# The halo row's value product on VectorE, the norms' inverse roots on GpSimd: one change to a two-layer kernel on eight cores

### What is the reference?

```python
def _layernorm(x, axis=-1, eps=1e-5):
    m = jnp.mean(x, axis=axis, keepdims=True)
    v = jnp.var(x, axis=axis, keepdims=True)
    return (x - m) / jnp.sqrt(v + eps)
...
def _L0_attn_ref(inputs, key_param_tokens, value_param_tokens):
    scores = jnp.einsum('bld,sd->bls', inputs, key_param_tokens)
    g = jax.nn.gelu(scores, approximate=False)
    l2 = jnp.linalg.norm(g, axis=-1, keepdims=True)
    w = g / l2 * jnp.sqrt(jnp.asarray(g.shape[-1], g.dtype))
    return jnp.einsum('bls,sv->blv', w, value_param_tokens)
...
    x_prev = jnp.concatenate([jnp.zeros((B, 1, C), x.dtype), x[:, :-1, :]], axis=1)
    xr = mu_r * x + (1.0 - mu_r) * x_prev
    xk = mu_k * x + (1.0 - mu_k) * x_prev
    r = jax.nn.sigmoid(jnp.einsum('btc,dc->btd', xr, W_r))
    k = jnp.einsum('btc,dc->btd', xk, W_k)
    k_act = jnp.square(jax.nn.relu(k))
    out = r * jnp.einsum('btc,dc->btd', k_act, W_v)
...
x = x + _layernorm(_L0_attn_ref(_layernorm(x, axis=-1), L0_attn_key_param_tokens, L0_attn_value_param_tokens), axis=-1)
x = x + _layernorm(_L0_ffn_ref(_layernorm(x, axis=-1), L0_ffn_W_r, L0_ffn_W_k, L0_ffn_W_v, L0_ffn_mu_r, L0_ffn_mu_k), axis=-1)
```

### What was edited?

The halo row keeps its score columns in chunk 1, but its value tile there is gone. VectorE copies the row's g (one number per key) aside as `hg`, and in the value tiles of chunks 1 to 4 multiplies each of the 32 blocks of values by it and adds it into `hsum`, nine blocks a chunk (five in the first tile, two in each other). At the end of chunk 4 `hsum` is split into two bf16 halves, and four matmuls with a matrix of ones add it over the partitions into all rows of a tile, which then takes the way of the others. The inverse roots of all norms but those of the first four tiles move from VectorE, seven or eight small operations, to GpSimd, a power and a product; VectorE leaves the variance behind. The other lines of the diff renumber tiles and declare the semaphores.

```diff
 TILES = [4, 3, 3, 3, 3, 4, 4, 4, 4]
 HALO = 1
+HV = 4
 NCH = len(TILES)
 FIRST = [sum(TILES[:c]) for c in range(NCH)]
-NT = [n + (c == HALO) for c, n in enumerate(TILES)]
+N1 = [n + (c == HALO) for c, n in enumerate(TILES)]
+B1 = [sum(N1[:c]) for c in range(NCH)]
+NT = [n + (c == HV) for c, n in enumerate(TILES)]
 BASE = [sum(NT[:c]) for c in range(NCH)]
 NTALL = sum(NT)
 COLS = [128 * n + 2 * (c == HALO) for c, n in enumerate(TILES)]
...
+def halo_keys(c, w):
+    if not HALO <= c <= HV:
+        return []
+    o = 9 * (c - HALO)
+    first, last = ((o, o + 5), (o + 5, o + 7), (o + 7, o + 9))[w]
+    return range(first, min(last, NSB))
...
+        hhi, hlo = [tmp[i].bitcast(BF16) for i in range(2)]
...
+            hsum = gT.bitcast(F32).rearrange("p (s k) -> p s k", k=256)[:, :, 224:256]
+            hg = gT.bitcast(F32).rearrange("p (s k) -> p s k", k=256)[:, :, 223:224]
...
+            roots = 0
+            def root(st, done, mask=None):
+                nonlocal roots
+                r, b = st[:, 20:21], st[:, 21:22]
+                pool.tensor_tensor(out=r, in0=st[:, 14:15], in1=half, op=ALU.pow
+                                   ).then_inc(s_root, 1)
+                roots += 1
+                pool.wait_ge(s_root, roots)
+                if mask is not None:
+                    pool.tensor_tensor(out=r, in0=r, in1=mask, op=ALU.mult).then_inc(s_root, 1)
+                    roots += 1
+                    pool.wait_ge(s_root, roots)
+                pool.tensor_scalar(out=b, in0=st[:, 12:13], scalar1=r, scalar2=-1.0,
+                                   op0=ALU.mult, op1=ALU.mult).then_inc(done, 1)
+            def ln1_root(c, i):
+                n = B1[c] + i
+                pool.wait_ge(s_v1, n + 1 - 4)
+                root(st1[n % 2], s_ln1)
+            def attn_root(c, t):
+                n = BASE[c] + t
+                pool.wait_ge(s_vp, n + 1)
+                root(stp[n % 2], s_post)
+            def ln2_root(c, t):
+                n = BASE[c] + t
+                pool.wait_ge(s_v2, n + 1)
+                if t >= TILES[c]:
+                    pool.wait_ge(s_msk, 16)
+                root(st2[n % 2], s_ln2, msk_sb[:, 0:1] if t >= TILES[c] else None)
+            def out_root(u):
+                pool.wait_ge(s_vy, u + 1)
+                root(sto[u % 2], s_yst)
...
+            pool.wait_ge(s_half, 1)
+            for c in range(NCH):
+                if c > 0:
+                    attn_root(c - 1, TILES[c - 1] - 1)
+                    if c == 1:
+                        ln2_root(0, 2)
+                    if c == HV + 1:
+                        attn_root(HV, TILES[HV])
+                    residual(BASE[c - 1] + TILES[c - 1] - 1)
+                    ln2_root(c - 1, TILES[c - 1] - 1)
+                    if c == HV + 1:
+                        residual(BASE[c] - 1)
+                        ln2_root(HV, TILES[HV])
+                if c == NCH - 1:
+                    load_weights()
...
+                for w in range(TILES[c]):
+                    if w >= 1:
+                        attn_root(c, w - 1)
+                    for i in ln1_during(c, w):
+                        ln1_root(c + 1, i)
+                    if w >= 1:
+                        residual(BASE[c] + w - 1)
+                        ln2_root(c, w - 1)
+            attn_root(NCH - 1, NT[-1] - 1)
+            residual(NTALL - 1)
+            ln2_root(NCH - 1, NT[-1] - 1)
             for u in range(32):
+                out_root(u)
...
+                if c == HALO:
+                    pe.matmul(ps_s[use % 3][:, t + 1:t + 2], ones, hi[:, COLS[c] - 1:COLS[c]],
+                              start=True, stop=False)
+                    i = pe.matmul(ps_s[use % 3][:, t + 1:t + 2], ones,
+                                  lo[:, COLS[c] - 1:COLS[c]], start=False, stop=True)
                 i.then_inc(p_l2, 1)
+            def halo_values(bank):
+                pe.wait_ge(s_hhl, 1)
+                for h in range(2):
+                    pe.matmul(bank[:, h * 512:(h + 1) * 512], ones,
+                              hhi[:, h * 512:(h + 1) * 512], start=True, stop=False)
+                    i = pe.matmul(bank[:, h * 512:(h + 1) * 512], ones,
+                                  hlo[:, h * 512:(h + 1) * 512], start=False, stop=True)
+                i.then_inc(p_o, 1)
             pe.wait_ge(s_ident, 1)
             def values(c, w, keys):
                 n = BASE[c] + w
-                o = 128 * w if w < TILES[c] else COLS[c] - 128
+                o = 128 * w
                 bank = attn_bank(n)
...
                 for w in range(NT[c]):
                     pe.wait_ge(s_yat, BASE[c] + w - 1)
-                    values(c, w, range(NSB))
+                    if w < TILES[c]:
+                        values(c, w, range(NSB))
+                    else:
+                        halo_values(attn_bank(BASE[c] + w))
...
+                    if c == HALO + 1 and s == 0:
+                        act.wait_ge(s_hg, 1)
+                    if c == HV + 1 and s == 0:
+                        act.wait_ge(s_hhl, 1)
                     act.activation(out=gT[:, s * 512:s * 512 + COLS[c]],
                                    in_=ps_s[use % 3][:, 0:COLS[c]], func=AF.Gelu
                                    ).then_inc(s_gel, 1)
...
+                    if c == HV + 1 and s == 6:
+                        attn_rows(HV, TILES[HV])
...
+                    if c == HV + 1 and s == 18:
+                        ln2_rows(HV, TILES[HV])
...
-            def scale_bias(st, sem_done, mask=None):
-                v, sh, y0 = st[:, 14:15], st[:, 15:16], st[:, 16:17]
-                a, y1, a2 = st[:, 17:18], st[:, 18:19], st[:, 19:20]
-                r, b = st[:, 20:21], st[:, 21:22]
-                stepped(dve.tensor_scalar(out=sh.bitcast(I32), in0=v.bitcast(I32), scalar1=1,
-                                          scalar2=None, op0=ALU.logical_shift_right))
...
-                stepped(dve.scalar_tensor_tensor(out=a2, in0=y1, scalar=v, in1=y1,
-                                                 op0=ALU.mult, op1=ALU.mult))
-                stepped(dve.scalar_tensor_tensor(out=r, in0=a2, scalar=-12.0, in1=y1,
-                                                 op0=ALU.add, op1=ALU.mult))
-                if mask is not None:
-                    stepped(dve.tensor_tensor(out=r, in0=r, in1=mask, op=ALU.mult))
-                dve.scalar_tensor_tensor(out=b, in0=st[:, 12:13], scalar=-1.0, in1=r,
-                                         op0=ALU.mult, op1=ALU.mult).then_inc(sem_done, 1)
...
             def attn_stats(c, t):
                 n = BASE[c] + t
                 st = stp[n % 2]
+                col = t if t < TILES[c] else 4
                 dve.wait_ge(p_o, n + 1)
                 if n >= 2:
                     dve.wait_ge(s_yat, n - 1)
                 moments(st, attn_bank(n))
-                stepped(dve.tensor_scalar(out=st[:, 14:15], in0=st[:, 13:14], scalar1=256.0,
-                                          scalar2=l2e[:, t:t + 1], op0=ALU.mult, op1=ALU.add))
-                scale_bias(st, s_post)
+                dve.tensor_scalar(out=st[:, 14:15], in0=st[:, 13:14], scalar1=l2e[:, col:col + 1],
+                                  scalar2=None, op0=ALU.add).then_inc(s_vp, 1)
...
+                if c == HALO:
+                    dve.tensor_scalar(out=l2e[:, 4:5], in0=ps_s[use % 3][:, TILES[c]:TILES[c] + 1],
+                                      scalar1=EPS / S, scalar2=None, op0=ALU.mult
+                                      ).then_inc(s_hl2, 1)
+                    dve.wait_ge(s_hl2, 1)
+                dve.tensor_scalar(out=l2e[:, 0:TILES[c]], in0=ps_s[use % 3][:, 0:TILES[c]],
+                                  scalar1=EPS / S, scalar2=None, op0=ALU.mult
                                   ).then_inc(s_l2, 1)
                 dve.wait_ge(s_l2, c + 1)
+            def halo_g():
+                dve.wait_ge(s_gel, NSB * (HALO + 1))
+                col = gT.rearrange("p (s k) -> p s k", k=512)[:, :, COLS[HALO] - 1:COLS[HALO]]
+                dve.tensor_copy(out=hg, in_=col
+                                ).then_inc(s_hg, 1)
+            def halo_sum(s):
+                V_s = V_sb[:, s * D:(s + 1) * D].rearrange("p (s k) -> p s k", k=32)
+                if s == 0:
+                    dve.wait_ge(s_hg, 1)
+                    dve.tensor_scalar(out=hsum, in0=V_s, scalar1=hg[:, 0, :], scalar2=None,
+                                      op0=ALU.mult).then_inc(s_hsum, 1)
+                else:
+                    dve.wait_ge(s_hsum, s)
+                    dve.scalar_tensor_tensor(out=hsum, in0=V_s, scalar=hg[:, s, :], in1=hsum,
+                                             op0=ALU.mult, op1=ALU.add).then_inc(s_hsum, 1)
+            def halo_hi_lo():
+                dve.wait_ge(p_l2, HV + 1)
+                dve.wait_ge(s_hsum, NSB)
+                dve_hi = hhi.rearrange("p (s k) -> p s k", k=32)
```

(126 more changed lines are left out.)

9 lines of the change are left out of this document (removed).

### What did one profiled run look like?

One profiled execution on the slowest core, in us unless ns is written; L12 is line 12 of the kernel. 1 busy time (PEld: TensorE's weight loads), 2 busy tenths in 40 slices (PEclk: granted clock), 3 DMA queues, 4 the chain that ended last, 5 costly groups with the idle time before them and its releaser, 6 DMA issues.

```text
span 1283.6 us, 20121 instructions; the slowest of 8 cores (1280.4 to 1283.6 us)
## 1 busy us (share of the span) xinstructions
PE 1242.5 (97%) x6050; PEld 588.5 (46%) x6050; DVE 923.5 (72%) x2214; ACT 417.5 (33%) x579; POOL 171.5 (13%) x94
## 2 busy tenths in 40 slices
PE   3998999999999999999999999999998999999996
PEld 1443554554554644444444444444443444444442
DVE  4772697686886877876876786687668777877745
ACT  1321332332423423322422332231143344433442
POOL 2000200201001001001001001101212211322222
PEclk9999999999999999999999999999998999999998
DMA  9998503303313143033114303235962454433231
GB/s 174 195 173 141 183 16 83 132 9 83 116 34 123 42 99 115 9 100 121 44 36 113 107 9 99 91 76 88 208 166 103 132 129 133 133 130 117 83 132 65
DMA packets 95162, 132.93 MB, mean 104 GB/s; under 512 B 67520, under 2 KB 67520, under 8 KB 92240
## 3 DMA queue, kind: packets, MB, share of 16 engines
q1 hardware_dynamic: 91600, 107.54, 28.1%
q0 software_dynamic: 3168, 23.07, 10.8%
q10 hardware_dynamic: 288, 1.05, 0.3%
HBM read 96.48 MB, written 42.21 MB: 108 GB/s over the span
## 4 chain that ended last, share of the span: by engine, by line
PE 95%; DVE 3%; DMA 1%; issue 1%; another core or an unknown queue 0%; ACT 0%; POOL 0%; DVEq 0%; SPq 0%; ACTq 0%; POOLq 0%
PE ps_s L403 35%; PE ps_o L434 35%; PE ps_k L478 9%; PE ps_v L508 8%; PE ps_r L493 8%; PE ps_e L434 1%; DMA yb<-xin 1%; DVE xrT L808 1%; DVE zb L818 0%; DVE sto L665 0%; DVE sto L664 0%; PE ps_o L382 0%; POOL x1b L371 0%; DVE xkT L808 0%
## 5 line engine op out<-in xcount | busy, mean ns | idle before, releaser
L434 PE MATMUL ps_o<-V_sb,gT 128*128 128x512 bf16 x2048 | 446.8, 379 | 4.3 <-DMA V_sb<-vv 3.3
L403 PE MATMUL ps_s<-ln1T,K_sb 128*128 128x512 bf16 (+2 forms) x2304 | 446.2, 356 | 1.1 <-DVE ln1T L702 1.1
L403 PEld LDWEIGHTS ps_s<-ln1T,K_sb 128*128 128x128 bf16 x2304 | 225.7, 98 | 220.4 <-issue 4.0
L434 PEld LDWEIGHTS ps_o<-V_sb,gT 128*128 128x128 bf16 x2048 | 199.6, 98 | 244.1 <-issue 5.5
L567 ACT ACTIVATE gT<-ps_s 128x512 bf16<-128x512 f32 (+2 forms) x288 | 158.0, 550 | 264.1 <-PE ps_s L403 263.9
L755 DVE TENSOR_TENSOR tmp<-gT 128x512 f32<-128x512 bf16 (+2 forms) x279 | 185.0, 665 | 54.0 <-ACT gT L567 33.8
L356 POOL TENSOR_TENSOR yb<-yb,xr 128x1024 f32<-128x1024 f32 x33 | 79.2, 2399 | 800.9 <-ACT yb L543 800.9
L763 DVE TENSOR_TENSOR acc<-acc,tmp 128x512 f32<-128x512 f32 (+2 forms) x279 | 179.3, 643 | 1.3 <-DVE acc L763 0.5
L478 PE MATMUL ps_k<-xkT,Wk_sb 128*128 128x512 bf16 x512 | 114.8, 386 | 3.4 <-ACT rl L605 3.4
L493 PE MATMUL ps_r<-Wr_sb,xrT 128*128 128x512 bf16 x512 | 115.7, 379 | 0.0
L508 PE MATMUL ps_v<-Wv_sb,kaT 128*128 128x512 bf16 x512 | 115.7, 379 | 0.0
(11 more groups left out here) (94 smaller groups left out, 645.7 us busy)
## 6 DMA issues: line engine op xcount, KB each, us to landing
x1s<-yb SPq DMA_DIRECT2D x32, 512.0 KB, 2.9
x1b<-x1s SPq DMA_DIRECT2D x32, 512.0 KB, 3.2
out<-x1b SPq DMA_DIRECT2D x32, 512.0 KB, 2.6
xr<-xin SPq DMA_DIRECT2D x31, 512.0 KB, 4.6
xa<-xin SPq DMA_DIRECT2D x27, 512.0 KB, 5.7
ln2d<-ln2b SPq DMA_DIRECT2D x33, 256.0 KB, 2.3
K_sb<-kT POOLq DMA_DIRECT2D x8, 1024.0 KB, 35.8
V_sb<-vv POOLq DMA_DIRECT2D x8, 1024.0 KB, 83.2
```

The costliest lines, as they stand in the source:

```text
L403: i = pe.matmul(ps_s[use % 3][:, 0:COLS[c]], K_sb[:, o + d * 512:o + d * 512 + 128], ln1T[:, d * 512:d * 512 + COLS[c]], start=(d == 0), s ...
L434: i = pe.matmul(bank[:, h * 512:(h + 1) * 512], gT[:, s * 512 + o:s * 512 + o + 128], V_sb[:, s * D + h * 512:s * D + (h + 1) * 512], star ...
```

### How long did it take before?

| what | before |
|---|---|
| median of 3 runs | 1286.09 us (1284.23 to 1286.64) |
| profiled execution: its own time, span of its slowest core | 1284.64 us, 1283.6 us |
| granted TensorE clock, by core | 0.992 to 0.996 |
| busy share: TensorE, VectorE, ScalarE, GpSimd | 97%, 72%, 33%, 13% |
| chain that ended last | TensorE 95%, VectorE 3%, DMA 1%, issue 1% |

### Faster or slower?

Change in run time: -1.5%.

The changed kernel took 1267.49 us (median; before 1286.32 us in the same comparison): a ratio of 0.9853, with a 95% interval of 0.9833 to 0.9872. One of the four runs, at 1520.04 us, had four cores at a granted clock of 0.81 to 0.82 and is left out of the ratio.

The account below looks back on a forecast made before the run. The prediction took TensorE, busy 97% of the span, to bound the kernel. It summed 1286.1 - 14.0 + 0.9 - 1.0 - 0.7 = 1271.3 us and predicted 1271.5 us, between 1269 and 1276.

Parts of the forecast that it names:

- the tile and its replacement: On TensorE: the halo's value tile of 64 matmuls goes, 14.0 us less; four ones matmuls replace it, 0.9 us more.
- the tail: After TensorE's last matmul: two small GpSimd operations, about 1 us with handovers, replace the Newton root, about 1 us less.
- the 3.4 us wait of TensorE for ScalarE: TensorE's one 3.4 us stall, said to be held up by the last attention norm: perhaps 0.7 us less.
- no new wait was forecast: The forecast sum, 1271.3 us, holds no term for an added TensorE wait.
- a remark in passing: On VectorE, value tiles: each norm also gets shorter, and the next chunk's squares start no later; no size given.
- the room on VectorE: Chunk 2's three 14 us value tiles: VectorE through its norms at 299.06, so 11 us of key sums fit.

### Why was the prediction right and wrong?

**The main cause.** TensorE bounds the kernel, and it had less to do and less to wait for. The halo row's value tile is gone from it, 14.0 us. And a wait for ScalarE in the feed-forward layer is gone, 6.4 us with the slow matmuls behind it, because VectorE without the Newton steps is no longer late. The tail gave 0.9 us; the ones matmuls cost 0.9 us and a new wait 1.4 us. The move of the roots is also what lets the other half pay: with the roots alone on GpSimd the kernel took 1281.8 us against 1288.5 us (ratio 0.9950, 6.6 us less); with the key sums alone, the roots left on VectorE, 1319.6 us (ratio 1.0244, 31 us more); with both the ratio is 0.9853, 18.8 us less. So the halves don't add: while the Newton steps stay on VectorE, moving the halo row's sums there is a loss.

**Right: the tile and its replacement.** The forecast took 14.0 us off and put 0.9 us on. TensorE reached the next chunk's scores 14.0 us earlier, and the ones matmul cost 0.9 us.

**Right: the tail.** One microsecond was forecast, with no row for the power on GpSimd to work it out from. In the last tile, from the variance to ScalarE's start, 2.09 us became 1.22 us, of which the power took 0.55 and the product 0.26 us, and the end came 0.9 us closer to the last product.

**Wrong, the step that failed: the 3.4 us wait of TensorE for ScalarE.** The forecast took perhaps 0.7 us off it: it held the last attention norm responsible and counted only that a root would be ready sooner. The wait does not come from there. It lies in the k product of the second feed-forward chunk: VectorE came to the gate of a tile of the first chunk, the product of its r and v halves, 6.4 us after TensorE had the v product done, held up by Newton operations and by mixes (each row blended with the one before it) that ran beside a GpSimd add. ScalarE's queue stood behind that tile's norm, and the relu that frees TensorE's bank stood behind that norm in ScalarE's queue. With the roots on GpSimd VectorE is on time and the whole wait goes. And this wait cost more than itself: behind 3.39 us of idleness the granted clock was 0.50, so the k product lost 3.0 us more of matmul time. 6.4 us instead of 0.7 us is the miss. It is VectorE's occupation that matters, not the root's latency: in these gates the root on GpSimd came no sooner (2.13 us from the variance to ScalarE's start, against 2.07 us before), and when the seven Newton operations were put back on VectorE in the gates as idle work, with the root still on GpSimd, 14 waits of 23.0 us together appeared and the kernel took 1300.6 us. Why that is so much more than the one wait of the kernel before stays open.

**Wrong, but small: no new wait was forecast.** The key sums delay the last norms of chunk 1, and ScalarE's gelu stands behind their rows, so TensorE waits 1.4 us on every core at the start of chunk 2. With the sums that stood in chunk 1's second and third tile moved to later chunks, it was gone on every core.

**Wrong in its reading, saved by a remark in passing: the room on VectorE.** The forecast read VectorE as through with its norms at 299.06, inside the first of three value tiles, and so found 11 us of sums easy to place. In the kernel before, that tile ran from 282.48 to about 296.5, when the first 8 of the 136 matmuls below were done, and VectorE's norms go on behind it:

```profile
294.72 29.51 PE L434 MATMUL ps_o<-V_sb,gT 128*128 128x512 bf16 x136
```

```profile
299.31 0.70 DVE L664 BATCH_NORM_STATS2 stp<-ps_o 128x6 f32<-128x512 f32 x1 [0.24 <-DVE l2e L776]
...
321.07 0.69 DVE L664 BATCH_NORM_STATS2 st<-yb 128x6 f32<-128x512 f32 x1 [4.41 <-POOL yb L356]
```

In all three tiles VectorE's only pause of over half a microsecond is that of 4.41 us. The forecast's remark that each norm also gets shorter was the condition on which the sums fit: with the key sums added and the long norms kept, VectorE was busy for only 74.3 us of a 92.7 us chunk, and yet TensorE waited 6.35 us at its start for ScalarE. Busy time leaves out the handovers between small operations, and it doesn't say when the engine comes to the norm that someone waits for.

With the sizes as measured the sum comes out: 1286.3 - 14.0 + 0.9 - 6.4 + 1.4 - 0.9 = 1267.3 us, and 1267.5 us were measured.

### What carries over to other kernels?

Follow a TensorE wait through all in-order queues behind it before pricing it: here it began as VectorE's backlog, built up over the two tiles before, and its price was the wait plus the slow-clock matmuls after it. When a change moves work onto an engine and other work off it, price each half alone and both together, since the effects need not add: here the same sums cost 1.4 us of waits with the room and tens of microseconds without it. Judge room by when the engine reaches the operation that someone waits for, not by its busy share.

### What did the hardware show that was not expected?

GpSimd's power of 128 x 1 numbers took 0.55 us alone, and 1.50 us beside two key sums of VectorE; the small product after it took 0.26 us and 0.94 us. The other way round, four mixes on VectorE took 4.83 us beside a 2.72 us add on GpSimd in the kernel before, and 2.73 us with no add beside them in the changed one. The Trainium skill, "SBUF — State Buffer", section "Who interferes with whom", says that a VectorE instruction with two inputs in SBUF contends with a GpSimd instruction that reads SBUF. The traces agree, in both directions, with the numbers just given.

An idle stretch of 3.39 us on TensorE was followed by a granted clock of 0.50, the 1.2 GHz level (0.50 to 0.69 over the same 3 us on the other cores), and 3.0 us of lost matmul time; the 1.42 us wait in chunk 2 of the changed kernel was followed by none: the 232 matmuls behind it took 37.86 us, 0.163 us each, as those of the next chunk did (41.76 us for 256). The length of the wait alone doesn't tell which it will be. With the key sums alone, a 3.78 us wait in the scores of chunk 2 had a granted clock of 1.00 behind it, and one of 6.35 us in chunk 3 had 0.50. With the idle Newton operations, 16 matmuls behind a wait of 2.51 us took 3.61 us, and behind one of 2.52 us they took 5.30 us.
